# A four-layer float32 network: three of its products by one level of Strassen's algorithm

## The diff under test

```diff
+    kept = nc.dram_tensor("kept", (len(first_save), P, SLAB), F32, kind="Internal").ap()
...
+            def load(g):                                                     # SyncE's queue
+                for q, source in zip(raw_no[g], at_kept or [w_slabs[at] for at in raw_slabs(la, m, s)]):
+                    if q >= RAWS:
+                        before, j = slab_of_raw[q - RAWS]
+                        if j == 1:
+                            by, count = join_no[before]
+                            sp.wait_ge(w_joined[by], count)
+                        else:
+                            sp.wait_ge(w_split, split_no[before])
+                            if before in save_no:
+                                sp.wait_ge(kept_stored[q % RAWS], 16 * save_no[before])
+                    sp.dma_start(stage[:, q % RAWS, :], source).then_inc(stage_loaded[q % RAWS], 16)
...
+                if g > 0:
+                    load(g)
+                if g >= 1 and g - 1 in save_no:
+                    save(g - 1)
```

A product's banks are taken into the outputs as they end: ScalarE copies M4 and applies bias and relu (M2, M3, and the two outputs that VectorE sums in SBUF), VectorE does the rest:

```diff
+                for f in range(la.ft):                                       # VectorE, after the last step
+                    wait_bank(dve, b, la, m, f)
+                    if m == "M2":
+                        nc.vector.tensor_scalar(x2, source, -1.0, None, ALU.mult).then_inc(m2_negated, 1)
+                    if m == "M5":
+                        nc.vector.tensor_tensor(x1, x1, source, ALU.subtract).then_inc(m5_taken, 1)
+                    if m == "M3":
+                        nc.vector.tensor_tensor(x2, source, x2, ALU.add).then_inc(m3_added, 1)
+                    if m == "M1":
+                        nc.vector.tensor_tensor(x2, source, x2, ALU.add).then_inc(m1_added, 1)
+                    if m == "M7":
+                        nc.vector.tensor_tensor(x1, source, x1, ALU.add).then_inc(m7_added, 1)
+                    if m == "M6":
+                        nc.vector.tensor_tensor(x2, source, x2, ALU.add).then_inc(m6_added, 1)
```

In M1 VectorE also adds x1 to x2, one more operation for each bank (`add_x1`). VectorE's order in a step, and TensorE's three matmuls:

```diff
+            for n, (b, la, i, k) in enumerate(order_of_tiles):               # VectorE
+                for t in sums_at(n):
+                    if t in sum_no:
+                        join_tile(t)
+                if k % la.steps == 0:
+                    g = slab_of(n) + AHEAD
+                    if g in join_no and join_no[g][0] == "dve":
+                        join_slab(dve, nc.vector, g)
+                    if g - 1 in split_no:
+                        split_slab(g - 1)
+                if n + 2 < len(order_of_tiles):
+                    split_tile(n + 2)
+                beside(b, la, m, k)
+                if k == la.kt - 1:
+                    finish(b, la, m)
...
+                    nc.tensor.matmul(to, wh, hi, start=k == 0 and not on, stop=False, skip_group_check=on)
+                    nc.tensor.matmul(to, wh, lo, start=False, stop=False, skip_group_check=on)
+                    done = nc.tensor.matmul(to, wl, hi, start=False, stop=end, skip_group_check=on)
```

More of the change, by code:

```diff
@@ L61, in build @@
-def build(nc, x, w_tiles, columns, out_bias, out, widths):
-    blocks = x.shape[0]
-    k_in, *outs = [w // P for w in widths]
+SLAB = 1024
+RAWS = 4
+SLABS = 4
+TILES = 4
+SUMS = 2
+AHEAD = 3
+PRODUCTS = {
[6 more added lines that the diff above has]
+    "M7": (((0, 1), (1, 1)), ALU.subtract, ((1, 0), (1, 1)), ALU.add),
+}
@@ new lines, with __init__ @@
+CONTINUES = {"M2": "M4", "M3": "M5", "M7": "M1"}
+HALVES = {"R1": 1, "R0": 0}
+FEATURE_ORDER = ((0, 2, 1, 3), (2, 3, 0, 1))
+class Layer:
+    def __init__(self, index, kt, ft, order, before):
+        self.index, self.kt, self.ft, self.order = index, kt, ft, order
+        self.steps = SLAB // P // ft
+        self.slabs = kt // self.steps
+        n = len(order)
+        own = {"slab": n * self.slabs, "tile": n * kt, "pe": n * (kt - 1 + ft),
+               "join": ft if n == 7 else 0, "w": (4 if n == 7 else 1) * self.slabs, "col": (2 if n == 7 else 1) * ft}
+        self.first = {k: before.get(k, 0) for k in own}
+        self.after = {k: before.get(k, 0) + own[k] for k in own}
@@ new lines, in build, with slab_at, tile_at, slab_of @@
+def build(nc, x, w_slabs, columns, out_bias, out, widths):
+    blocks = x.shape[0]
+    k_in = widths[0] // P
+    tiles = [w // P for w in widths]
+    one_by_one = ("M4", "M2", "M5", "M3", "M1", "M7", "M6")
+    in_turn = ("M4", "M5", "M2", "M3", "M1", "M6", "M7")
+    layers, before = [], {}
+    for i, order in enumerate((one_by_one, one_by_one, in_turn)):
+        layers.append(Layer(i, tiles[i] // 2, tiles[i + 1] // 2, order, before))
+        before = layers[-1].after
+    layers.append(Layer(3, tiles[3], tiles[4], ("R1", "R0"), before))
+    total = layers[-1].after
+    L1, L2, L3, L4 = layers
+    assert [la.ft for la in layers] == [8, 8, 4, 4] and k_in == 4 and total["w"] == w_slabs.shape[0]
+    order_of_slabs = [(b, la, i, s) for b in range(blocks) for la in layers
+                      for i in range(len(la.order)) for s in range(la.slabs)]
+    order_of_tiles = [(b, la, i, k) for b in range(blocks) for la in layers
+                      for i in range(len(la.order)) for k in range(la.kt)]
+    def slab_at(b, la, i, s):
+        return b * total["slab"] + la.first["slab"] + i * la.slabs + s
+    def tile_at(b, la, i, k):
+        return b * total["tile"] + la.first["tile"] + i * la.kt + k
+    def slab_of(n):
+        b, la, i, k = order_of_tiles[n]
+        return slab_at(b, la, i, k // la.steps)
+    def bank_count(b, la, m, f):
+        return b * total["pe"] + la.first["pe"] + la.order.index(m) * (la.kt - 1 + la.ft) + la.kt + f
+    def used(n):
+        b, la, i, k = order_of_tiles[n]
+        if k == la.kt - 1:
+            return bank_count(b, la, la.order[i], la.ft - 1)
+        return b * total["pe"] + la.first["pe"] + i * (la.kt - 1 + la.ft) + k + 1
+    def joins(b, la, f):
+        return b * total["join"] + la.first["join"] + f + 1
+    def halves_done(b, m, f):
+        return (b * 2 + L4.order.index(m)) * L4.ft + f + 1
+    def raw_slabs(la, m, s):
+        if la is L4:
+            return [la.first["w"] + s]
+        return [la.first["w"] + (o * 2 + k) * la.slabs + s for o, k in PRODUCTS[m][0]]
+    def parts(la, m, k):
+        if la is L4:
+            return [(k // L3.ft, HALVES[m], k % L3.ft)]
+        return [(half, r, k) for half, r in PRODUCTS[m][2]]
+    first_save, saves_by = {}, [[0] * RAWS for _ in range(2)]
+    from_kept, save_no, raw_no, split_no, join_no = {}, {}, {}, {}, {}
+    saves, raws, splits, pairs = [0] * RAWS, 0, 0, {"dve": 0, "pool": 0}
+    for g, (b, la, i, s) in enumerate(order_of_slabs):
+        m = la.order[i]
+        key = (la.index, m, s)
+        from_kept[g] = b > 0 and key in first_save
+        raw_no[g] = [raws + j for j in range(1 if from_kept[g] else len(raw_slabs(la, m, s)))]
+        raws += len(raw_no[g])
+        splits += 1
+        split_no[g] = splits
+        if len(raw_no[g]) == 2:
+            by = "dve" if la is L2 else "pool"
+            pairs[by] += 1
+            join_no[g] = (by, pairs[by])
+            first_save[key] = len(first_save)
+            slot = raw_no[g][0] % RAWS
+            saves[slot] += 1
+            save_no[g] = saves[slot]
+            saves_by[1][slot] = saves[slot]
+    slab_of_raw = {q: (g, j) for g, qs in raw_no.items() for j, q in enumerate(qs)}
+    sum_no, tile_of_sum = {}, []
+    for n, (b, la, i, k) in enumerate(order_of_tiles):
+        if len(parts(la, la.order[i], k)) == 2:
+            sum_no[n] = len(tile_of_sum)
+            tile_of_sum.append(n)
+    def sums_at(n):
+        late = [t for t in (n + 2, n + 3) if t < len(order_of_tiles)]
+        return [t for t in late if (t == n + 2) == (order_of_tiles[t][1] is L2 and order_of_tiles[t][2:] == (0, 0))]
+    kept = nc.dram_tensor("kept", (len(first_save), P, SLAB), F32, kind="Internal").ap()
@@ L106, in build @@
-        tiles, chunks = tile, chunk
-        assert tiles == w_tiles.shape[0] and layers[3].quads == 1
-        assert layers[2].quads == k_in
+        bank = [ctx.enter_context(nc.psum_tensor(f"bank{i}", [P, N], F32)) for i in range(8)]
+        x_raw = [odd[:, 0, r, 4:8, :] for r in range(2)]
+        x_acc = [odd[:, 1, 0, 4 + r, :] for r in range(2)]
+        x_tmp = [odd[:, 1, 0, 6, :], odd[:, 1, 0, 7, :], odd[:, 1, 1, 4, :], odd[:, 1, 1, 5, :]]
+        out_row = [odd[0:1, 1, 1, 6, :], odd[0:1, 1, 1, 7, :]]
@@ L111, in build @@
+        features = [even[:, 0, r, 0:4, :] for r in range(2)]
+        last = [even[:, 1, r, 0:4, :] for r in range(2)]
+        n_bias = total["col"]
+        cross_w, cross_b, w_out = n_bias, n_bias + k_in, n_bias + 2 * k_in
         cols_loaded, out_bias_loaded = sem("cols_loaded"), sem("out_bias_loaded")
-        first_x_loaded = [sem(f"first_x{k}_loaded") for k in range(k_in)]
-        x_loaded = sem("x_loaded")
-        stage_loaded = [sem(f"stage{i}_loaded") for i in range(STAGES)]
+        x_loaded = [sem(f"x{r}_loaded") for r in range(2)]
@@ L115, in build @@
```

(237 more changed lines are left out.)

469 lines of the change are left out of this document (259 added, 210 removed).

## The program it belongs to

```python
xw = x @ cross_w
h = x * xw[:, None] + cross_b + x
h = jax.nn.relu(h @ W1.T + b1)      # 512 -> 2048
h = jax.nn.relu(h @ W2.T + b2)      # 2048 -> 2048
h = jax.nn.relu(h @ W3.T + b3)      # 2048 -> 1024
h = jax.nn.relu(h @ W4.T + b4)      # 1024 -> 512
return h @ Wo.T + bo
```

## Baseline

| what | value |
|---|---|
| median time (3 runs: 2643.02, 2644.04, 2644.66 us) | 2644.04 us |
| span of the profiled execution | 2643.0 us |
| TensorE matmuls, busy | 11552, 99% of the span |
| VectorE busy | 950.9 us, 36% |
| ScalarE busy | 901.6 us, 34% |
| GpSimd busy | 0.4 us |
| bytes from HBM, mean rate | 260.08 MB, 98 GB/s |
| mean granted clock of TensorE | 0.999 |
| share of TensorE in the chain of work that ended last | 99% |

### One profiled run, no edit

One profiled execution on the slowest core, in us unless ns is written; L12 is line 12 of the kernel. 1 busy time (PEld: TensorE's weight loads), 2 busy tenths in 40 slices (PEclk: granted clock), 3 DMA queues, 4 the chain that ended last, 5 costly groups with the idle time before them and its releaser, 6 DMA issues.

```text
span 2643.0 us, 32916 instructions
## 1 busy us (share of the span) xinstructions
PE 2622.9 (99%) x11552; PEld 2169.7 (82%) x11552; DVE 950.9 (36%) x1028; ACT 901.6 (34%) x1157; POOL 0.4 (0%) x5
## 2 busy tenths in 40 slices
PE   7999999999999999999999999999999999999999
PEld 6888888888888888888888888888888888888887
DVE  5323443234422344223452234522344223442222
ACT  5322353223422335322252333422234333352222
POOL 0000000000000000000000000000000000000000
PEclk9999999999999999999999999999999999999999
DMA  4232332232332223222233222322223222222221
GB/s 136 96 96 96 100 110 100 95 96 95 111 101 98 95 95 109 97 95 95 96 110 97 99 97 95 111 95 96 97 96 115 95 95 95 95 96 95 95 97 54
DMA packets 70888, 260.42 MB, mean 99 GB/s; under 512 B 8010, under 2 KB 8010, under 8 KB 69970
## 3 DMA queue, kind: packets, MB, share of 16 engines
q1 hardware_dynamic: 70866, 260.12, 29.7%
HBM read 260.08 MB, written 0.02 MB: 98 GB/s over the span
## 4 chain that ended last, share of the span: by engine, by line
PE 99%; DVE 0%; DMA 0%; SPq 0%; ACT 0%; issue 0%; DVEq 0%
PE bank L404 33%; PE bank L405 33%; PE bank L406 33%; DMA stage<-w_tiles 0%; PE bank L412 0%; PE bank L413 0%; DVE x_raw L328 0%; SPq L193 0%; DVE w_lo L247 0%; DVE feat_lo L334 0%; DVE relu L323 0%; ACT w_hi L205 0%; DVE acc L268 0%; DVE out_row L352 0%; DVE acc_lo L344 0%
## 5 line engine op out<-in xcount | busy, mean ns | idle before, releaser
L404 PE MATMUL bank<-odd_hi,w_hi 128*128 128x512 f32 x2304 | 896.3, 389 | 0.0
L405 PE MATMUL bank<-odd_lo,w_hi 128*128 128x512 f32 x2304 | 896.3, 389 | 0.0
L406 PE MATMUL bank<-odd_hi,w_lo 128*128 128x512 f32 x2304 | 896.3, 389 | 0.0
L247 DVE TENSOR_TENSOR w_lo<-stage,w_hi 128x1024 fp32r<-128x1024 f32 x480 | 588.0, 1225 | 522.4 <-ACT w_hi L205 488.9
L205 ACT ACTIVATE w_hi<-stage 128x1024 fp32r<-128x1024 f32 x480 | 509.6, 1062 | 602.0 <-PE bank L406 589.6
L218 ACT ACTIVATE relu<-bank,cols 128x512 f32<-128x512 f32 x352 | 242.8, 690 | 1128.7 <-PE bank L406 1128.7
L404 PEld LDWEIGHTS bank<-odd_hi,w_hi 128*128 128x128 f32 x2304 | 432.4, 188 | 90.0
L406 PEld LDWEIGHTS bank<-odd_hi,w_lo 128*128 128x128 f32 x2304 | 432.4, 188 | 89.8
L405 PEld LDWEIGHTS bank<-odd_lo,w_hi 128*128 128x128 f32 x2304 | 432.4, 188 | 89.6
L404 PE MATMUL bank<-even_hi,w_hi 128*128 128x512 f32 x1024 | 398.3, 389 | 0.0
L405 PE MATMUL bank<-even_lo,w_hi 128*128 128x512 f32 x1024 | 398.3, 389 | 0.0
(11 more groups left out here) (34 smaller groups left out, 452.3 us busy)
## 6 DMA issues: line engine op xcount, KB each, us to landing
stage<-w_tiles SPq DMA_DIRECT2D x480, 512.0 KB, 3.3
x_raw<-x SPq DMA_DIRECT2D x7, 1024.0 KB, 6.1
x_raw<-x SPq DMA_DIRECT2D x4, 256.0 KB, 4.2
out<-out_row SPq DMA_DIRECT2D x8, 2.0 KB
cols<-columns SPq DMA_DIRECT2D x1, 28.0 KB, 1.9
bias_out<-out_bias SPq DMA_DIRECT2D x1, 0.0 KB
```

Of the source, the lines that this page charges most:

```text
L247: nc.vector.tensor_tensor(w_lo[:, slot, :], stage[:, slot % STAGES, :], w_hi[:, slot, :].bitcast(F32), ALU.subtract).then_inc(w_split, 1)
L404: nc.tensor.matmul(target[:], wh, hi[:, k, :], start=k == 0, stop=False)
L405: nc.tensor.matmul(target[:], wh, lo[:, k, :], start=False, stop=False)
L406: last = nc.tensor.matmul(target[:], wl, hi[:, k, :], start=False, stop=k == layer.k - 1)
```

## Forecast, written ahead of the run

The prediction took TensorE to bound the kernel: 2337 us for matmuls, start and tail, plus 64 for layers 1 and 3 and 75 for block 0's layer 2, about 2476 us; predicted 2475 us, range 2395 to 2590.

## Measured

New time over old: 0.9351, so faster.

The changed kernel takes 2472.89 us (median of 4 runs, 2470.12 to 2475.61) where the kernel before takes 2644.01 (median of 4). The ratio is 0.9351, 95% interval [0.9338, 0.9365]: 6.5% faster, and 2 us from the forecast. The profiled execution took 2470.12 us, with a span of 2468.3.

What follows compares the result with a forecast made beforehand.

Steps and rivals of the forecast that it cites:

- Matmuls, start and tail: Whole kernel: about 10208 matmuls in 2304 us, with some 33 us for a longer start and the tail, 2337 us.
- Layers 1 and 3 short of VectorE: Layers 1 and 3, every block: VectorE's work nearly fills TensorE's time, so 16 us a block is charged, 64 us in all.
- M1, with 16 operations on banks, overruns its 11 us by 5: Product M1: VectorE's work, with 16 operations on banks, takes 5 us more than the product's 11 us.
- The count: Layer 1: 14 x 1.22 + 84 x 0.69 = 75 us of VectorE against 76 us of TensorE; layer 3 about 141 against 152.
- The way to a slower time that the forecast named: Layers 1 and 3: VectorE waits for every product's last bank, +114 us a block, about 2870 us with block 0; slower 0.06.
- Block 0, layer 2 (75 us): Block 0, layer 2: load waits for split, VectorE for load; 7 to 8 us a step against 5.4, 40 steps, about 75 us.
- GpSimd's sums ... should mostly hide: Block 0: GpSimd's sums of raw pairs have a cycle of two steps and should mostly hide; no time charged.
- should run layer 2 at TensorE's pace: Blocks 1 to 3, layer 2: they load no more than before, so TensorE sets the pace; no loss charged.

## Review

### Why the prediction was right, and which of its terms were not

Below, block 0 is the first 1024 rows, in which every summed slab is loaded as a pair of raw slabs, summed, and stored for the later blocks. A step of layer 2 is 24 matmuls, 5.4 us. What a layer loses is its time less its matmuls at 0.2267 us, their distance where TensorE never rests.

**What made the kernel faster: fewer matmuls, and TensorE kept busy in three blocks of four.** 10208 matmuls instead of 11552, at 0.2267 us apiece in both kernels, are 305 us less. Block 0 gave 126 us of that back, because its summed weights are loaded as pairs. With one raw slab in place of each pair, no sums and no store, the kernel took 2345.1 us against 2472.9, so the pairs cost 128 us. The measured total is 171 us less.

**Matmuls, start and tail (2337 us forecast): right.** Measured are 22.6 us to the first layer's first matmul, 2313 us of matmuls behind it and 5 us of tail, 2341 us. The forecast's 0.2257 us a matmul was 0.4% low: of the 443 matmuls that it read in 100 us, two are cut by the window's edges.

**Layers 1 and 3 short of VectorE (64 us over four blocks): wrong.** Blocks 1 to 3 lose 1 us together, 0.3 us a block instead of 16, in all layers. The step that failed is "M1, with 16 operations on banks, overruns its 11 us by 5": the overrun was charged as a loss, although input tiles are made two steps ahead of their use. In M1 of layer 1 in block 1 VectorE works without a pause from 770.2 to 796.9 us, 16 us beyond the end of M1 on TensorE, and TensorE loses 0.2 us in M1 and 0.1 in the product after it. So VectorE's excess is carried into the products behind. That the lead of two steps is what allows it is argued from the program; no run shortened the lead. The count was too high besides: a mean duration was summed where the distance between starts was wanted. Three operations of VectorE in layer 1 of block 1, from the timeline of the changed kernel (start us, us, engine, line):

```profile
749.04 0.68 DVE L438 TENSOR_TENSOR joined<-even 128x512 f32<-128x512 f32 x1
749.64 1.22 DVE L427 TENSOR_TENSOR w<-stage,w 128x1024 fp32r<-128x1024 f32 x1
750.78 0.68 DVE L449 TENSOR_TENSOR t_lo<-joined,t_hi 128x512 fp32r<-128x512 f32 x1
```

An operation of 0.68 us is followed after 0.60, one of 1.22 after 1.14. By these distances layer 1 needs 14 x 1.14 + 84 x 0.60 = 66 us of VectorE, about the 65.9 that it is busy in that layer, and not 75. That the smaller count alone explains the missing loss is unlikely: filled up with operations that nothing reads, to 70 us in layer 1 and 138 in layer 3, VectorE cost TensorE 1.3 us more a block in layer 1 and nothing in layer 3. The way to a slower time that the forecast named, VectorE waiting for the last bank of every product at 114 us a block, did not come: it is 0.3 us.

The Trainium skill, "VectorE: DVE Perf Modes", in the section on the TRN2 errata, has both numbers: (N + 151)/0.96 ns for a float32 `tensor_tensor`, and 58 + N cycles for an operation from SBUF to SBUF at 0.96 GHz, of which it says that it falls short of the duration of a single operation. For N = 512 they make, as estimates, 691 and 594 ns; this trace agrees with the first as the duration in a row (0.68 to 0.69 us) and with the second as the distance between two in a row (0.60).

**Block 0, layer 2 (75 us): mechanism right, size near, in part by luck.** The forecast said that VectorE waits for a load, then adds, then splits, and that the load waits for VectorE's split: 7 to 8 us a step. The trace shows 8.2 us (5.3 for the load's second half, 0.3 to issue it, 1.2 for the sum, 1.1 for the split) and a loss of 84 us. Charged in full, 40 such turns (median 8.27 us against 5.44) would have made 113 us. The two stretches of pairs, 16 and 24 turns long, lost 30 and 54 us, some 14 less each than that. The slabs split ahead when a stretch begins would explain it, but no run tested it; the forecast left this lead out here too.

The ring is one of order. With the split put ahead of the sum, the same instructions and bytes took 2428.0 us instead of 2472.9, and layer 2's loss fell to 46 us. Not storing the sums, with the old order, left 48 us; both edits left none. So two rings lie side by side, each longer than TensorE's 5.4 us a step: VectorE's order (8.2 us, 7.3 without the store), and the store of a sum that must land before its buffer is loaded again (7.1 us). Opening one leaves the other, and only the pair of edits frees the layer. Throughput was not the limit of the first ring: without the store, layer 2 lost 48 us in the old order while moving 146 GB/s, and nothing in the new order while moving 173. In the second ring the wait for the store and its bytes were only taken away together, so their shares stay open.

The Trainium skill, "PSUM — Partial Sum Buffer", section on engine and sequencer instructions, says that the queues of ScalarE, VectorE and GpSimd are strict FIFO. The runs agree: a split whose data were ready stood behind a sum that waited for a load, and the exchange of the two was worth 45 us.

**Block 0, layers 1 and 3 ("GpSimd's sums ... should mostly hide"): wrong.** They lose 19 and 23 us, a term that the forecast put at nothing, without a duration for such a sum. Without the store they lose 10 and 11, without pairs 2 and none. So the store that the forecast left out is about half of it; what makes up the other 21 us is open.

**The total is right partly by luck.** The forecast charged 63 us too much for blocks that are hardly short of VectorE, 51 us too little for block 0 (75 against 126), and 4 us too little for matmuls, start and tail: the errors cancel. That blocks 1 to 3 "should run layer 2 at TensorE's pace" held, with no loss that the trace shows.

### What to carry to other kernels

When a buffer is freed by an instruction, and the engine that runs it must first wait for the load into the next buffer, the load's latency is paid in every step: put what frees a buffer ahead of what waits for one, and look for a second ring (here the store) before counting on the gain. More stage buffers, the other way to open such a ring, were not tried here. A one-time stage such as block 0 needs its own budget: it was a quarter of the work here and made 126 of the 133 us that were lost behind the first matmul. For an engine's load sum the distances between starts, not the mean durations. Before a burst is charged as a loss, ask how much of it the lead can take up; here a burst of 5 us cost 0.3.

### What the runs showed of the hardware that was not expected

A 512 KB store among loads is dear for its neighbours as well: stores landed 6.1 us after issue, and the second load of a pair took 5.4 us with them and 4.4 without (medians). A sum of two 128x1024 float32 slabs took 2.67 us on GpSimd and 1.22 on VectorE. Operations of VectorE that wait for nothing started 0.08 us before the one ahead had ended by the profile (0.60 us apart at a duration of 0.68).
